# First dt and u kept from PSUM, prologue steps moved between engines, and 44 unread matmuls in PE's gaps

### Which function is being tuned?

```python
# x: (16, 256, 32, 32); L = 1024 pixels are the tokens
x = x + L0(gn(x))       # gn: GroupNorm, 32 groups
x = x + L1(gn(x))

def L0(x):              # nearest of 256 words by cosine
    sim = einsum('bchw,nc->bnhw', x / norm(x), words / norm(words))
    dist = (1 - sim) * 0.5
    r = (min(dist, 1) < 0.625)
    return x * (1 - r) + words[argmin(dist, 1)] * r

def L1(x):              # LayerNorm, Mamba on 4 channel chunks of 64, LayerNorm, projection
    xn = layer_norm(tokens(x))
    for chunk in 4 chunks:                      # d_inner 128, 16 states
        xi, z = split(chunk @ in_proj)
        xc = silu(causal_conv4(xi) + conv_b)
        dt, B, C = split(xc @ x_proj);  dt = softplus(dt @ dt_proj + dt_b)
        h_t = exp(dt_t * A) * h_{t-1} + dt_t * xc_t * B_t;   y_t = h_t . C_t
        y = (y + xc * D) * silu(z);   out = y @ out_proj + skip * chunk
    return proj(layer_norm(all chunks)) + proj_b
```

### What was edited?

The words' cast and the late weights' DMA issues move behind the first sums. The GroupNorm moments and Newton steps of the prologue move from GpSimd to VectorE. ScalarE computes the first half's reciprocal root ahead of the second half's square. GpSimd's scaling waits until both halves of chunk 0 stand in `xs`. PE gets 10, 16 and 18 bf16 matmuls of 128x512 whose results nothing reads. Three units of u, not two, come from PSUM; dt quarters 0 and 1 are copied from PSUM into `dtq` by ScalarE instead of being read back.

```diff
-FIRST_UNITS = 2
+FIRST_DT = 2
+FIRST_U = 3
...
-            + ["set_dtw", "set_pb", "a_index0", "a_index1", "a_word00", "a_word10", "a_word01", "a_word11", "a_group1"]
+            + ["set_dtw", "set_pb", "set_busy10", "a_index0", "a_index1", "a_word00", "a_word10", "a_word01", "a_word11",
+               "set_busy16", "a_group1", "set_busy18"]
...  # SP
+            for q in range(FIRST_DT, NQ):
+                load_dt(0, q)
             load_c(0, 0)
-            load_dt(0, 2)
-            load_u(0, 2)
-            await_(s_dtq[2], 16)
-            load_dt(0, 3)
-            load_u(0, 3)
-            await_(s_uq[2], 16)
-            for q in range(FIRST_UNITS):
-                load_dt(0, q)
-            await_(s_uq[3], 16)
+            for q in range(FIRST_U, NQ):
+                load_u(0, q)
...  # GpSimd, a_scale of the prologue
                     pool.wait_ge(al_rs, h + 1)
-                    bank, use = banks(kind, b, (f"a_mean{h}", 0))
-                    pool.wait_ge(m_free[bank], use)
+                    pool.wait_ge(s_xs[0], 32)
...
-            for name in ("a_mom0", "a_newton0", "a_which0", "a_which1", "a_which2", "a_mom1", "a_newton1",
-                         "a_scale0", "a_scale1"):
+            for name in ("a_which0", "a_which1", "a_which2", "a_scale0", "a_scale1"):
...  # ScalarE
             act.preload_act_table_set("natural_log_exp_and_others")
             do("a_sum00", "pro", -1, 0)
+            for dst, src, done in ((ym[:, 0, 0:3 * P], w_first, s_w), (wdt4, w_dt, s_w), (late_wb[:], late_b, s_w),
+                                   (late_w[:], late, s_w), (wp[:], w_proj, s_w)):
+                act.dma_start(dst, src).then_inc(done, 16)
...
-                         "a_affine11", "a_msq0", "a_msq1", "a_rs0", "a_rs1"):
+                         "a_affine11", "a_msq0", "a_rs0", "a_msq1", "a_rs1"):
...
-                if g < FIRST_UNITS:
+                if g < FIRST_U:
                     for h in range(2):
                         act.wait_ge(first_u, 2 * g + h + 1)
-                        last = act.activation(uq[:, g, h * HALF:(h + 1) * HALF], mb[:, (6, 0)[g] + h, :], ACT.Copy)
+                        last = act.activation(uq[:, g, h * HALF:(h + 1) * HALF], mb[:, (6, 0, 2)[g] + h, :], ACT.Copy)
                     last.then_inc(s_uq[g], 16)
+                if g < FIRST_DT:
+                    act.activation(dtq[:, g, :], first_pair[g], ACT.Copy).then_inc(s_dtq[g], 16)
...  # VectorE: a_mom and a_newton as GpSimd had them, in chained steps
+                    link(dve.tensor_scalar(gsm[:, 6, :], gsm[:, 0, :], GN_EPS, -0.5, ALU.add, ALU.mult))
+                    dve.wait_ge(a_rstd[g], 1)
+                    link(dve.tensor_tensor(gsm[:, 3, :], gsm[:, 2, :], gsm[:, 2, :], ALU.mult))
+                    link(dve.tensor_tensor(gsm[:, 7, :], gsm[:, 6, :], gsm[:, 3, :], ALU.mult))
...
+            do("a_sum01", "pro", -1, 0)
             dve.wait_ge(s_early, 16 * 2)
             link(dve.tensor_copy(word_hml[:, 0, :, :], word_f))
-            do("a_sum01", "pro", -1, 0)
             link(dve.tensor_tensor(word_r, word_f, word_hml[:, 0, :, :], ALU.subtract))
-            do("a_gm0", "pro", -1, 0)
+            for name in ("a_gm0", "a_mom0", "a_newton0"):
+                do(name, "pro", -1, 0)
...  # PE
+                elif name.startswith("set_busy"):
+
+                    _, use = banks(kind, b, (name, 0))
+                    bank = enter(kind, b, (name, 0))
+                    for _ in range(int(name[8:])):
+                        last = pe.matmul(mb[:, bank, :], word_hml[:, 0, 0, 0:P],
+                                         word_hml[:, 0, :, :].rearrange("p k c -> p (k c)"), start=True, stop=True)
+                    last.then_inc(m_full[bank], 1)
+                    pe.wait_ge(m_full[bank], use)
+                    pe.sem_inc(m_free[bank], 1)
...
-            pe.wait_ge(decayed, 1)
-            for h in range(2):
-                spread_first(0, u, 1, h).then_inc(first_u, 1)
+            for q in range(1, FIRST_U):
+                pe.wait_ge(s_dtq[q - 1], 16)
+                for h in range(2):
+                    spread_first(2 * q - 2, u, q, h).then_inc(first_u, 1)
```

More of the change, by code:

```diff
@@ L205, in build @@
         product = mb[:, 6:8, :].rearrange("p h l -> p (h l)")
-        first_pair = [mb[:, 2 * i:2 * i + 2, :].rearrange("p h l -> p (h l)") for i in range(FIRST_UNITS)]
+        first_pair = [mb[:, 2 * i:2 * i + 2, :].rearrange("p h l -> p (h l)") for i in range(FIRST_DT)]
         dtq = sb("dtq", [P, NQ, L])
@@ L853, in do @@
                 elif name.startswith("a_xn"):
-                    if kind == "pro":
+                    if kind == "pro" and h == 0:
                         act.wait_ge(first_scaled, 2)
-                    act.wait_ge(al_n, 2 * t + 2)
+                    else:
+                        act.wait_ge(al_n, 2 * t + 2)
                     at_least(act, s_xs[3], 32 * t)
@@ L883, in decay @@
                 n = 64 * b + 16 * c + g
-                if n < FIRST_UNITS:
+                if n < FIRST_DT:
                     act.wait_ge(first_dt, n + 1)
-                elif g < NQ or n < NQ + FIRST_UNITS:
-                    act.wait_ge(s_dtq[g % NQ], 16 * (4 * b + c + 1))
+                elif g < NQ:
+                    act.wait_ge(s_dtq[g], 16 * (4 * b + c + 1))
+                elif n < NQ + FIRST_DT:
+                    act.wait_ge(s_dtq[g % NQ], 16)
                 at_least(act, scanned, n - DECAYS + 1)
-                act.activation(decays[:, n % DECAYS, :], first_pair[n] if n < FIRST_UNITS else dtq[:, g % NQ, :], ACT.Exp,
+                act.activation(decays[:, n % DECAYS, :], first_pair[n] if n < FIRST_DT else dtq[:, g % NQ, :], ACT.Exp,
                                scale=a_neg[:, g:g + 1]).then_inc(decayed, 1)
@@ L902, in turn @@
                                 do(name, kind, b, c)
-            for dst, src, done in ((early_w[:], early, s_early), (word_f, words.rearrange("(k p) c -> p k c", p=P), s_early),
-                                   (ym[:, 0, 0:3 * P], w_first, s_w), (wdt4, w_dt, s_w), (late_wb[:], late_b, s_w),
-                                   (late_w[:], late, s_w), (wp[:], w_proj, s_w)):
+            for dst, src, done in ((early_w[:], early, s_early), (word_f, words.rearrange("(k p) c -> p k c", p=P), s_early)):
                 act.dma_start(dst, src).then_inc(done, 16)
@@ L1037, in do @@
                     dve.tensor_copy(gm[:].rearrange("p a j -> p (a j)"), mb[:, bank, 0:2 * NJ]).then_inc(m_free[bank], 1)
+                elif name.startswith("a_mom"):
+                    g = int(name[-1])
+                    bank, use = banks(kind, b, (f"a_group{g}", 0))
+                    link = chain(p_mom[g], 0)
+                    dve.wait_ge(m_free[bank], use)
+                    link(dve.tensor_tensor(gsm[:, 3, :], gm[:, 0, :], gm[:, 0, :], ALU.mult))
+                    link(dve.tensor_tensor(gsm[:, 0, :], gm[:, 1, :], gsm[:, 3, :], ALU.subtract))
+                elif name.startswith("a_newton"):
+                    g = int(name[-1])
+                    link = chain(p_newton[g], 0)
+                    link(dve.tensor_scalar(gsm[:, 6, :], gsm[:, 0, :], GN_EPS, -0.5, ALU.add, ALU.mult))
+                    dve.wait_ge(a_rstd[g], 1)
+                    link(dve.tensor_tensor(gsm[:, 3, :], gsm[:, 2, :], gsm[:, 2, :], ALU.mult))
+                    link(dve.tensor_tensor(gsm[:, 7, :], gsm[:, 6, :], gsm[:, 3, :], ALU.mult))
+                    link(dve.scalar_tensor_tensor(out=gsm[:, 4, :], in0=gsm[:, 7, :], scalar=1.5, in1=gsm[:, 2, :],
+                                                  op0=ALU.add, op1=ALU.mult))
+                    link(dve.scalar_tensor_tensor(out=gsm[:, 5, :], in0=gm[:, 0, :], scalar=-1.0, in1=gsm[:, 4, :],
+                                                  op0=ALU.mult, op1=ALU.mult))
                 elif name.startswith("a_pick"):
@@ L1210, in _ @@
                 do(name, "pro", -1, 0)
-            for name in ("a_gm1", "a_affine10", "a_affine11"):
+            for name in ("a_gm1", "a_mom1", "a_newton1", "a_affine10", "a_affine11"):
                 do(name, "pro", -1, 0)
@@ L1437, in sum_pair @@
                     if n == 0:
-                        pe.wait_ge(decayed, FIRST_UNITS)
+                        pe.wait_ge(s_uq[FIRST_U - 1], 16)
                     at_least(pe, y_taken, 4 * b + c)
```

### What does the profiler show before the change?

One profiled execution on the slowest core, in us unless ns is written; L12 is line 12 of the kernel. 1 busy time (PEld: TensorE's weight loads), 2 busy tenths in 40 slices (PEclk: granted clock), 3 DMA queues, 4 the chain that ended last, 5 costly groups with the idle time before them and its releaser, 6 DMA issues.

```text
span 634.2 us, 4648 instructions; the slowest of 8 cores (623.7 to 634.2 us)
## 1 busy us (share of the span) xinstructions
PE 383.1 (60%) x1224; PEld 128.7 (20%) x1224; DVE 531.9 (84%) x438; ACT 322.9 (51%) x391; POOL 391.5 (62%) x237
## 2 busy tenths in 40 slices
PE   1874660748777447862774368367757782545376
PEld 0732220215332102210121012012211220011012
DVE  2554575587998997999899999999999999999965
ACT  3322564893556455793269246824952576134403
POOL 1001205379475894699587949894699669856620
PEclk9976895865788857795668567678967786556569
DMA  5001148404811175034923581484018422821101
GB/s 176 1 1 67 33 133 216 152 8 142 253 35 33 37 227 172 0 70 136 261 83 88 159 301 55 140 223 154 34 58 233 145 99 90 240 105 53 79 1 67
DMA packets 23010, 72.31 MB, mean 114 GB/s; under 512 B 3140, under 2 KB 3652, under 8 KB 22472
## 3 DMA queue, kind: packets, MB, share of 16 engines
q1 hardware_dynamic: 21984, 70.27, 37.2%
q10 hardware_dynamic: 1000, 1.74, 1.0%
HBM read 55.22 MB, written 13.11 MB: 108 GB/s over the span
## 4 chain that ended last, share of the span: by engine, by line
DVE 42%; PE 16%; POOL 13%; issue 10%; ACT 9%; DMA 9%; SPq 1%; DVEq 0%; ACTq 0%; POOLq 0%
DVE state L1146 23%; DVE banks L1138 13%; POOL state L650 7%; DMA dtq<-dt_scratch 7%; PE banks L1377 2%; ACT decays L889 2%; PE banks L1449 2%; PE banks L1419 2%; PE banks L1306 1%; PE banks L1397 1%; DMA ym<-in_words 1%; PE banks L1441 1%; PE banks L1538 1%; PE banks L1353 1%; POOL gt L639 1%
## 5 line engine op out<-in xcount | busy, mean ns | idle before, releaser
L650 POOL TENSOR_TENSOR state<-state,cg 128x1024 f32<-128x1024 f32 x127 | 296.4, 2353 | 114.6 <-DMA cg<-c_scratch 57.5
L1146 DVE TENSOR_TENSOR_SCAN state<-decays,banks 128x1024 f32<-128x1024 f32 x128 | 292.6, 2286 | 4.6 <-DVE where L1049 0.5
L889 ACT ACTIVATE decays<-dtq,a_neg 128x1024 f32<-128x1024 f32 x126 | 141.3, 1142 | 157.7 <-DMA dtq<-dt_scratch 100.1
L1138 DVE TENSOR_TENSOR banks<-banks,uq 128x1024 f32<-128x1024 f32 x128 | 157.6, 1232 | 30.8 <-PE banks L1429 15.0
L1449 PE MATMUL banks<-state,late_w 128*32 128x512 f32 x512 | 103.5, 839 | 51.3 <-POOL state L650 51.2
L1429 PE MATMUL banks<-bcs,late_w 32*128 32x512 f32 x128 | 51.3, 882 | 98.3 <-DVE banks L1138 98.3
L1306 PE MATMUL banks<-xs,wtap 128*128 128x512 f32 x64 | 37.4, 734 | 26.7 <-ACTq L711 16.3
L1429 PEld LDWEIGHTS banks<-bcs,late_w 32*128 32x128 f32 x128 | 13.5, 244 | 132.5 <-issue 132.5
L1449 PEld LDWEIGHTS banks<-state,late_w 128*32 128x32 f32 x512 | 14.4, 127 | 122.4 <-POOL state L650 99.6
L1377 PE MATMUL banks<-wordn_t,gt 128*128 128x256 f32 x64 | 22.5, 515 | 5.8 <-ACT gt L823 5.8
L1441 PE MATMUL banks<-xc,late_w 128*128 128x512 f32 x32 | 25.5, 944 | 0.0
(11 more groups left out here) (191 smaller groups left out, 516.8 us busy)
## 6 DMA issues: line engine op xcount, KB each, us to landing
cg<-c_scratch SPq DMA_DIRECT2D x32, 512.0 KB, 5.2
dtq<-dt_scratch SPq DMA_DIRECT2D x32, 512.0 KB, 7.8
uq<-u_scratch SPq DMA_DIRECT2D x30, 512.0 KB, 8.4
xs<-xn SPq DMA_DIRECT2D x14, 256.0 KB, 3.7
x_scratch<-xt SPq DMA_DIRECT2D x2, 1024.0 KB, 8.1
dt_scratch<-rl SPq DMA_DIRECT2D x8, 256.0 KB, 2.2
u_scratch<-e_z SPq DMA_DIRECT2D x8, 256.0 KB, 2.4
dt_scratch<-rl SPq DMA_DIRECT2D x16, 128.0 KB, 2.4
```

The costliest lines, as they stand in the source:

```text
L650: pool.tensor_tensor(v, v, cg[:, k % C_SLOTS, :], ALU.mult).then_inc(gated, 1)
L889: act.activation(decays[:, n % DECAYS, :], first_pair[n] if n < FIRST_UNITS else dtq[:, g % NQ, :], ACT.Exp, scale=a_neg[:, g:g + 1]).then ...
L1138: dve.tensor_tensor(product, bp, uq[:, g % NQ, :], ALU.mult).then_inc(bx_done, 1)
L1146: dve.tensor_tensor_scan(state[:, n % STATES, :], decays[:, n % DECAYS, :], product, 0.0, ALU.mult, ALU.add).then_inc(scanned, 1)
```

### How long did it take before?

| what | value |
|---|---|
| median of 3 runs | 630.31 us (630.21 to 630.88) |
| profiled execution | 636.12 us, span 634.2 us on the slowest core |
| DVE / POOL / PE / ACT busy | 84% / 62% / 60% / 51% of the span |
| DVE casts the words, then takes the first BN statistics | 9.00, 9.57 us |
| first group matmul; first pixel norms on PE | 11.53; 18.26 us |
| second group matmul; LayerNorm statistics on PE | 51.09; 57.18 us |
| first multiply of the scan; fifth multiply | 89.54; 117.49 us |
| granted PE clock, 40 to 50 / 50 to 60 / 60 to 70 / 70 to 80 us | 0.80 / 0.54 / 0.95 / 0.83 |
| granted PE clock, 80 to 90 / 90 to 100 / 100 to 110 us | 1.00 / 0.76 / 0.50 |

### What happened to the run time?

Run time went down by 1.8%.

The changed kernel took 619.26 us (median of 4 runs, 618.85 to 619.77) against 630.34: a ratio of 0.9823, 95% interval 0.9806 to 0.984. It is faster by 11.1 us, a little over half of the 19.3 forecast. On a second chip the pair stood at 619.94 and 632.28 us, ratio 0.9802 (0.9779 to 0.9826). Ratios are of means, without the profiled execution and without those in which one die's cores ran at a lower clock and took longer; medians are of all executions.

A forecast was written before the change was run, and what follows sets the result against it. No engine full: one chain hopping between engines and queues until the fifth scan step, then VectorE's scan sets the pace. Prologue 12.4 plus scan start 8.5 gave 20.9 us, 19.3 kept as some would be hidden: 611 us, between 604 and 618.

The forecast's parts named there:

- the start of the scan: First to fifth decay: dt quarters 0 and 1 copied from PSUM, three reloads instead of six, silu frees banks sooner; 8.5 us.
- the word matmuls: 24 matmuls in the prologue, kept at 2.4 GHz by the unread matmuls, so the second addition comes 2.2 us sooner.
- the statistics: LayerNorm statistics in the prologue: the first four matmuls fall from 3.78 to 1.88 us, giving 1.9.
- the xc matmuls: Second xc matmuls, in the prologue on PE, run at the high clock: 1.0 us saved.
- The start: Kernel start: moments no longer wait behind the words, Newton steps go to VectorE, less some costs on ScalarE: 2.4 us saved.
- the second Newton chain: Prologue: VectorE idled 3.70 us for GpSimd; the steps take about 2.5 on VectorE, saving 1.2.
- the first reciprocal root: LayerNorm statistics in the prologue: taking this root ahead of the second square gives 1.5 us.
- Each pair of xs writes: Prologue: GpSimd's scaling waits until xs is written, so a pair takes 0.85 us instead of 1.92, twice: 2.2 saved.
- The forecast's rival: 44 unread matmuls at low clock, 19 us against gaps of about 11; time stays at 632 (within 0.2% 0.02, slower 0.02).

### Why was the prediction wrong in size and right in direction?

The prediction said faster, by 19.3 us (611 us) after a sum of 20.9, because a prologue of hops between engines gets shorter and a reload leaves the scan's start. The direction and the mechanism of most steps held; the time came out at 619.26 us, 11.1 below before. At the fifth multiply of the scan, as a mean over the cores, the change is 13.3 us ahead. Of the 7.6 us that the sum has more, 2.9 are a stretch that got longer and stood in the sum as nothing (from dt to the first decay, 9.12 us for 6.19), 2.6 the start of the scan, and 1.3 the word matmuls; small terms make up the rest.

**What made the kernel faster.** Two parts of about equal weight, neither of them the unread matmuls. With dt and u kept from PSUM alone the kernel took 625.98 us against 633.97 for before on the same chip, 8.0 us less, ratio 0.9891, and the stretch from the first decay to the fifth multiply fell from 26.27 to 20.64 us. With the whole change but no unread matmuls it took 619.04 against 632.28, ratio 0.9805, and with them 619.94, ratio 0.9802. At the fifth multiply, as a mean over the cores, the PSUM part alone is 5.4 us ahead and all but the unread matmuls 13.1. The moves between engines are the difference; they were not run alone.

**The step that failed: the clock's gain was counted, its return was not.** The prediction gave the unread matmuls 2.2 us at the word matmuls, 1.9 at the statistics and 1.0 at the xc matmuls, and set nothing against them behind dt. Against the kernel without them they save 3.8 us from the word matmuls to dt (34.52 for 38.33). All of it, 3.9 us, is lost from dt to the first decay (8.89 for 5.03). Two mechanisms do this, each taken away by itself in a run:

- A wait. Each of the three groups took a place in the rotation of the eight PSUM banks, so the last prologue matmuls moved by three banks, and the two halves of B and C came to stand in banks 7 and 0. The first spread of dt writes bank 0, and so waits for ScalarE's copy of the second half: it starts 2.55 us behind the start of dt's last addition (which takes 0.69), on every core, and 0.75 without the unread matmuls. With the same matmuls written to banks in use anyway, it is 0.75 again.
- The clock. On the slowest core PE stands idle for 5.12 us there and spreads dt at 0.50 of full speed, 1.2 GHz. With 16 more unread matmuls in that gap the wait stays, the clock is 1.00 on that core, and from the spread to the first decay it takes 4.11 us on the six cores that were granted 1.00 in the gap (4.9 on two at 0.81), instead of 6.56 as a mean.

Taking one of the two away did not bring the time down by a measurable amount. Without the wait the first decay came 1.1 us sooner and the fifth multiply 0.3; with the gap filled, on the six cores at full clock, 2.7 and 2.1, and their spans ended where the change's did (613.6 us for 613.7). Part of it goes to a next wait: the fourth multiply waits for a reload of u on three of eight cores in the one run and on five of these six in the other, and in the change on none in one trace and on one core in a second. What takes the rest is open.

**The second miss: the scan start was sized on one core.** The prediction took 8.5 us from the slowest core of a profiled execution that was 5.8 us above the median. There it took 30.07 us from the first decay to the fifth multiply (87.42 to 117.49), the longest of the eight. The mean of the cores is 26.27, and 20.32 after: 5.9 us, not 8.5. The mechanism was as forecast; on its own this part shortens the same stretch by 5.6. The first decay on that core, in the kernel before:

```profile
87.42 1.11 ACT L889 ACTIVATE decays<-banks,a_neg 128x1024 f32<-128x1024 f32 x1 [1.24 <-PE banks L1486]
```

**Smaller terms.** The start was forecast at 2.4 and measured 2.3; the second Newton chain 1.2 and 1.5. The statistics came as forecast: the first four matmuls fell from 3.7 to 1.95, and the first reciprocal root, which had stood 1.46 us behind its input, starts 0.03 behind it. The word matmuls gave 0.95, not 2.2, because the first of them still ran at the low clock: the ten unread matmuls before them did not hold it on half of the cores (9.4 us to the second group matmul on some, 11.1 on others). The second xc matmuls, forecast at 1.0, gave about 0.5 up to dt.

Each pair of xs writes fell from 1.92 to 1.09, not to 0.85, which gives 1.7 for two and not 2.2. The prediction's reason was GpSimd's overlap. In the kernel before, core 2, GpSimd's product of 1.76 us lies over the write at 67.06; in the kernel after, core 6, both products start behind the second pair, at 64.53:

```profile
66.38 1.76 POOL L629 TENSOR_TENSOR gt<-gt,rs 128x512 f32<-128x512 f32 x1 [10.83 <-ACT rs L679]
```

```profile
65.78 2.49 POOL L625 TENSOR_TENSOR gt<-gt,rs 128x512 f32<-128x512 f32 x2 [30.89 <-DVE xs L1104]
```

All the runs with the scaling moved have 1.09, and the run without the move 1.92; no run moved it alone. The Trainium skill's page "SBUF — State Buffer" says in "SBUF: two separate sides" that a VectorE instruction in a two-port mode, or with two SBUF inputs against a GpSimd one that reads SBUF, and a GpSimd instruction hold a shared pair of ports one at a time, each for its whole instruction. The trace fits that, with 1.92 beside GpSimd and 1.09 without; no run here shows in which mode the write ran.

**Rival.** The forecast's rival had the unread matmuls at the low clock, 19 us in all, and a time of 632. In the kernel after they ran at the high clock on all cores: ten in 2.32 us, and the 16 and 18 together in 8.5 with the second group matmul between them. They cost nothing where they stand, only behind.

### What carries over to other kernels?

Matmuls that only hold the clock are worth what they leave at the end of the chain: look for the next place where PE idles, and for buffers whose rotation they shift. Size a term on the mean over the cores and on a usual execution, not on the longest wait of the slowest core. When a saving is made ahead of a stage that also waits for something else, check which wait then ends last.

### What was not expected of the hardware?

- Leaving matmuls out made later ones faster: without the 44 unread ones, the spread of dt ran at the high clock on all 8 cores (4.28 us each), with them on none (5.5 to 7.8). Before the change it was mixed, 4.3 to 6.7.
- Holding five weight loads back until the first sums were issued did not move the arrival of x by more than executions differ: ScalarE's first sum started at 6.24 us for 6.54 (means), and at 6.24 to 6.78 in the six traces with the loads held back. VectorE's first statistics, which no longer wait for the words, moved from 10.59 to 8.38.
